# Four-layer graph network: x v in single fp32 matmuls, target scores by transposes, scratch in PSUM, new stage order

### What is the reference?

```python
# layer 0: masked attention
A = exp(8 * tanh((x@q) @ (x@k).T / sqrt(128) / 8)) * adj
x = layernorm(x + (A / A.sum(-1)) @ x @ v)
# layer 1: edge gates
x_h = elu(x @ Wi + bi)
a_src = x_h @ We[:H, 0];  a_tgt = x_h @ We[H:, 0]
e = sigmoid(a_tgt[:, :, None] + a_src[:, None, :] + be[0]) * mask(adj)
recv = elu(concat([e @ x_h, x_h * e.sum(-1)]) @ Wn + bn)
x = layernorm(x + concat([recv, x_h]) @ Wm + bm)
# layer 2: Chebyshev convolution with I, L and 2 L L - I, L made of adj; relu, layernorm
# layer 3: five steps of a gated unit (update z, reset r, candidate hv), layernorm
h = (1 - z) * h + z * tanh(adj-messages @ w5.T + (r * h) @ u5.T + biases)
```

### What does the change do?

It does five things. The product x v of layer 0 becomes one fp32 matmul for each tile of 128 nodes, from an fp32 copy of x turned, instead of three fp32r passes; ScalarE makes this copy into H, and VectorE's low part of x now waits for it. The target scores become the 130th column of w, so that they come out of the gates product, and four transposes of that column, repeated over 128 columns, spread them over the partitions; before, one fp32 matmul of 512 columns did it. The source bias of the edges moves from VectorE to ScalarE. The candidate of the gated unit and the exponentials of the two elu go to PSUM instead of SBUF. All four order lists are new.

```diff
 ORDER "tensor" (layers 0 and 1 only)
-        scores01.0 x0.3 query.2 scores01.1 scores23.0 scores01.2 scores23.1 query.3 mix.0 scores01.3 scores23.2 mix.1 scores23.3
-        mix.2 x1.0 mix.3 x1.1 xh.0 xh.1 x1.2 gates.0 edges.0 gates.1 xh.2 edges.1 gates.2 x1.3 edges.2 xh.3 agg.0 sums1.0
-        gates.3 self.0 agg.1 edges.3 sums1.1 agg.2 self.1 out1.0 sums1.2 self.2 agg.3 out1.1 sums1.3 self.3 out1.2 out1.3 x2.1
+        t4.3- scores01.1 x0.3 query.2 scores23.0 scores23.1 scores01.2 query.3 scores23.2 mix.0 scores01.3 mix.1 scores23.3
+        mix.2 x1.0 mix.3 x1.1 xh.0 xh.1 gates.0 x1.2 edges.0 xh.2 gates.1 edges.1 agg.0 x1.3 gates.2 sums1.0 xh.3 edges.2 self.0
+        agg.1 gates.3 edges.3 sums1.1 out1.0 self.1 agg.2 sums1.2 agg.3 self.2 out1.1 sums1.3 self.3 out1.2 out1.3 x2.1 x2.0
...
-        h_new = [E[s][:, 2, :] for s in range(SLOTS)]
+        h_new = [psA[s][:, :] for s in range(SLOTS)]
 ScalarE
             def stage_x0(s, r):
                 turn(s, r, "x0")
+                nc.scalar.copy(H[s][:, :], psA[s][:, :]).then_inc(copied[s], 1)
             def stage_xh(s, r):
-                nc.scalar.activation(U[s][:, 0:N], psB[s][:, :], ACT.Exp, bias=bi_sb[:, :]).then_inc(exp_done[s], 1)
+                nc.scalar.activation(psA[s][:, :], psB[s][:, :], ACT.Exp, bias=bi_sb[:, :]).then_inc(exp_done[s], 1)
             def stage_edges(s, r):
-                act.wait_ge(vector_done[s], VECTORS * r + VECTOR["src_bias"])
+                act.wait_ge(copied[s], COPIES * r + COPIED["w"])
+                nc.scalar.activation(src_bias[s][:, :].unsqueeze(2), xw[s][:, :, D:D + 1], ACT.Identity,
+                                     scale=0.5, bias=half_be[:, :]).then_inc(biased[s], 1)
+                act.wait_ge(biased[s], r + 1)
                 act.wait_ge(product[s], PRODUCTS * r + PRODUCT["tgt"])
             def stage_self(s, r):
-                nc.scalar.activation(U[s][:, 0:N], psA[s][:, :], ACT.Exp, bias=bn_sb[:, :]).then_inc(exp_done[s], 1)
+                nc.scalar.activation(psB[s][:, :], psA[s][:, :], ACT.Exp, bias=bn_sb[:, :]).then_inc(exp_done[s], 1)
 VectorE
             def stage_x0(s, r):
-                turn(s, r, "x0")
+                dve.wait_ge(copied[s], COPIES * r + COPIED["x0"])
+                lo_part(xT_lo[s][:, :], psA[s][:, :], xT_hi[s][:, :]).then_inc(xT_lo_ready[s], 1)
-            def stage_gates(s, r):
-                dve.wait_ge(copied[s], COPIES * r + COPIED["w"])
-                nc.vector.tensor_scalar(src_bias[s][:, :].unsqueeze(2), xw[s][:, :, D:DS], be_sb[:, :], 0.5,
-                                        ALU.add, ALU.mult).then_inc(vector_done[s], 1)
 TensorE
             def stage_query(s, r):
                 for t in range(TILES):
-                    c = slice(t * P, (t + 1) * P)
-                    last = three_pass(psA[s][:, t * D:(t + 1) * D], xT_hi[s][:, c], xT_lo[s][:, c], v_hi[:, :], v_lo[:, :])
+                    last = nc.tensor.matmul(psA[s][:, t * D:(t + 1) * D], H[s][:, t * P:(t + 1) * P], v_sb[:, :],
+                                            start=True, stop=True)
             def stage_edges(s, r):
-                pe.wait_ge(copied[s], COPIES * r + COPIED["w_last"])
-                nc.tensor.matmul(psB[s][:, :], tgt_rows[:, :], H[s][:, :], start=True, stop=True).then_inc(product[s], 1)
+                pe.wait_ge(copied[s], COPIES * r + COPIED["w"])
+                transpose_tiles(psB[s], lambda t: xw[s][:, t, D + 1:D + 2].to_broadcast([P, P])).then_inc(product[s], 1)
```

More of the change, by code:

```diff
@@ L38 @@
     "tensor": """
-        uh4.2- r4.2- t4.0- rh4.1- m4.3- v4.2- t4.1- x0.0 rh4.2- uh4.3- r4.3- x0.1 v4.3- t4.2- rh4.3- query.0 x0.2 query.1 t4.3-
-        scores01.0 x0.3 query.2 scores01.1 scores23.0 scores01.2 scores23.1 query.3 mix.0 scores01.3 scores23.2 mix.1 scores23.3
-        mix.2 x1.0 mix.3 x1.1 xh.0 xh.1 x1.2 gates.0 edges.0 gates.1 xh.2 edges.1 gates.2 x1.3 edges.2 xh.3 agg.0 sums1.0
-        gates.3 self.0 agg.1 edges.3 sums1.1 agg.2 self.1 out1.0 sums1.2 self.2 agg.3 out1.1 sums1.3 self.3 out1.2 out1.3 x2.1
@@ L43 @@
[L43 to L46, removed]
@@ L47 @@
-        rh2.1 v2.2 rh2.2 t2.0 v2.3 t2.1 rh2.3 m3.0 m3.1 t2.2 uh3.0 t2.3 r3.0 m3.2 uh3.2 uh3.1 v3.0 r3.1 m3.3 rh3.0 v3.1 rh3.1
-        uh3.3 r3.3 r3.2 t3.0 v3.3 v3.2 rh3.3 rh3.2 t3.1 m4.0 m4.1 t3.2 uh4.0 r4.0 uh4.1 v4.0 m4.2 r4.1 t3.3 rh4.0 v4.1
+        t4.0- m4.3- uh4.3- x0.0 uh4.2- r4.2- r4.3- v4.2- t4.1- rh4.2- v4.3- x0.1 rh4.3- query.0 t4.2- query.1 x0.2 scores01.0
+        t4.3- scores01.1 x0.3 query.2 scores23.0 scores23.1 scores01.2 query.3 scores23.2 mix.0 scores01.3 mix.1 scores23.3
+        mix.2 x1.0 mix.3 x1.1 xh.0 xh.1 gates.0 x1.2 edges.0 xh.2 gates.1 edges.1 agg.0 x1.3 gates.2 sums1.0 xh.3 edges.2 self.0
@@ new lines @@
+        agg.1 gates.3 edges.3 sums1.1 out1.0 self.1 agg.2 sums1.2 agg.3 self.2 out1.1 sums1.3 self.3 out1.2 out1.3 x2.1 x2.0
+        x2.2 cheb01.0 cheb01.1 x2.3 cheb01.2 cheb23.1 cheb01.3 cheb23.0 cheb23.2 cheb23.3 lap1.1 lap1.3 lap2.1 lap2.3 x3.0 m0.0
+        x3.1 uh0.0 m0.1 uh0.1 x3.2 r0.0 r0.1 m0.2 uh0.2 x3.3 v0.1 rh0.1 v0.0 rh0.0 r0.2 m0.3 v0.2 t0.0 t0.1 uh0.3 r0.3 rh0.2
+        m1.1 m1.0 v0.3 uh1.1 t0.2 rh0.3 r1.1 uh1.0 m1.2 r1.0 v1.1 t0.3 uh1.2 r1.2 v1.0 rh1.0 m1.3 v1.2 t1.0 rh1.1 rh1.2 m2.0
@@ L49 @@
+        uh1.3 r1.3 t1.1 t1.2 v1.3 m2.1 uh2.1 m2.2 r2.1 rh1.3 uh2.0 r2.0 v2.1 rh2.1 uh2.2 r2.2 t1.3 v2.0 t2.1 v2.2 rh2.2 m2.3
+        m3.1 uh2.3 r2.3 rh2.0 v2.3 t2.2 rh2.3 uh3.1 r3.1 t2.0 m3.2 m3.0 v3.1 rh3.1 uh3.2 r3.2 uh3.0 r3.0 t2.3 t3.1 v3.0 rh3.0
+        m3.3 v3.2 uh3.3 r3.3 rh3.2 v3.3 t3.0 m4.1 m4.0 rh3.3 uh4.0 t3.2 uh4.1 r4.1 r4.0 t3.3 v4.0 rh4.0 v4.1 rh4.1 m4.2
     """,
     "scalar": """
-        r4.3- x0.0 v4.3- rh4.3- x0.1 query.0 x0.2 query.1 scores01.0 query.2 x0.3 scores01.1 scores23.0 norm3.0- scores23.1
@@ L52 @@
[L52 to L59, removed]
@@ L60 @@
-        r3.2 split3.1 v3.2 rh3.2 t3.1 m4.0 v3.3 rh3.3 split3.2 t3.2 r4.0 m4.1 split3.3 v4.0 m4.2 t3.3 r4.1 rh4.0 v4.1 r4.2 rh4.1
-        m4.3 v4.2 rh4.2
+        t3.3- v4.1- rh4.1- m4.2- m4.3- r4.2- x0.0 r4.3- v4.2- rh4.2- x0.1 v4.3- query.0 rh4.3- query.1 x0.2 scores01.0
+        scores01.1 query.2 x0.3 scores23.0 norm3.0- scores01.2 scores23.1 query.3 norm3.1- scores23.2 norm3.2- scores01.3
+        scores23.3 norm0.0 norm3.3- x1.0 norm0.1 x1.1 xh.0 norm0.2 xh.1 gates.0 x1.2 edges.0 xh.2 gates.1 edges.1 norm0.3
@@ new lines @@
+        sums1.0 x1.3 gates.2 xh.3 edges.2 self.0 sums1.1 gates.3 edges.3 sums1.2 self.1 sums1.3 self.2 self.3 norm1.0 norm1.1
+        x2.1 x2.0 norm1.2 x2.2 norm1.3 cheb01.1 x2.3 cheb01.2 cheb01.0 cheb01.3 cheb23.0 cheb23.1 cheb23.2 cheb23.3 lap1.1
+        lap1.3 norm2.0 x3.0 norm2.1 x3.1 m0.0 norm2.2 m0.1 x3.2 r0.0 norm2.3 m0.2 r0.1 x3.3 v0.1 v0.0 rh0.0 r0.2 rh0.1 m0.3 t0.1
+        split0.1 t0.0 split0.0 v0.2 rh0.2 r0.3 m1.1 m1.0 t0.2 split0.2 v0.3 rh0.3 r1.1 r1.0 m1.2 t0.3 split0.3 v1.1 r1.2 v1.0
@@ L62 @@
+        rh1.0 t1.0 m1.3 rh1.1 v1.2 rh1.2 r1.3 t1.1 split1.1 split1.0 m2.0 t1.2 m2.1 split1.2 r2.1 m2.2 v1.3 rh1.3 r2.0 v2.1
+        rh2.1 t1.3 r2.2 t2.1 split2.1 split1.3 v2.0 v2.2 m2.3 rh2.2 m3.1 r2.3 rh2.0 t2.2 split2.2 v2.3 rh2.3 t2.0 split2.0 m3.2
+        r3.1 m3.0 v3.1 rh3.1 r3.0 r3.2 t2.3 split2.3 split3.1 v3.0 t3.1 rh3.0 m3.3 split3.0 r3.3 v3.2 t3.0 v3.3 rh3.2 m4.1 m4.0
+        split3.2 rh3.3 r4.1 r4.0 t3.2 v4.0 split3.3 rh4.0
     """,
     "vector": """
-        t2.3- m3.1- r3.0- r3.1- m3.3- m3.2- rh3.0- r3.3- rh3.1- r3.2- t3.0- t3.1- rh3.2- m4.0- t3.2- rh3.3- r4.0- m4.1- m4.2-
@@ L65 @@
[L65 to L72, removed]
@@ L73 @@
-        m2.1 t1.3 r2.0 m2.2 r2.1 m2.3 rh2.0 r2.2 r2.3 rh2.1 t2.0 rh2.2 t2.1 m3.0 rh2.3 t2.2
+        rh1.3- r2.0- rh2.1- t1.3- r2.2- t2.1- m2.3- rh2.2- r2.3- m3.1- rh2.0- t2.2- t2.0- m3.2- r3.1- m3.0- rh2.3- rh3.1- r3.0-
+        t2.3- r3.2- m3.3- rh3.0- t3.1- r3.3- t3.0- rh3.2- m4.1- m4.0- rh3.3- r4.1- r4.0- t3.2- rh4.0- t3.3- last.0- rh4.1- m4.2-
+        m4.3- spread3.0- r4.2- x0.0 r4.3- last.1- spread3.1- rh4.2- x0.1 query.0 last.2- rh4.3- query.1 spread3.2- last.3- x0.2
+        scores01.0 query.2 spread3.3- x0.3 scores23.0 scores01.1 scores01.2 query.3 scores23.1 sums0.0 scores23.2 spread0.0
@@ new lines @@
+        sums0.1 scores01.3 scores23.3 spread0.1 sums0.2 spread0.2 x1.0 sums0.3 x1.1 xh.0 spread0.3 xh.1 x1.2 edges.0 xh.2
+        edges.1 x1.3 sums1.0 xh.3 edges.2 self.0 sums1.1 edges.3 self.1 out1.0 spread1.0 sums1.2 self.2 sums1.3 out1.1 spread1.1
+        self.3 out1.2 spread1.2 out1.3 spread1.3 x2.0 x2.1 x2.2 cheb01.1 x2.3 cheb01.0 cheb01.2 cheb01.3 cheb23.0 cheb23.1
+        cheb23.2 cheb23.3 lap1.1 lap_lo.1 lap1.3 lap_lo.3 lap2.1 spread2.0 lap2.3 spread2.1 x3.0 spread2.2 x3.1 spread2.3 m0.0
@@ L74 @@
+        m0.1 x3.2 m0.2 r0.1 r0.0 x3.3 rh0.0 rh0.1 r0.2 m0.3 t0.1 t0.0 r0.3 rh0.2 m1.1 t0.2 m1.0 rh0.3 r1.0 m1.2 r1.1 t0.3 r1.2
+        rh1.0 t1.0 m1.3 rh1.1 rh1.2 t1.1 t1.2 r1.3 m2.1 m2.0 m2.2 r2.1
     """,
     "gpsimd": """
```

(54 more changed lines are left out.)

### What did one profiled run look like?

One profiled execution on the slowest core, in us unless ns is written; L12 is line 12 of the kernel. 1 busy time (PEld: TensorE's weight loads), 2 busy tenths in 40 slices (PEclk: granted clock), 3 DMA queues, 4 the chain that ended last, 5 costly groups with the idle time before them and its releaser, 6 DMA issues.

```text
span 1965.2 us, 26575 instructions
## 1 busy us (share of the span) xinstructions
PE 1839.3 (94%) x9419; PEld 1435.2 (73%) x9419; DVE 1370.4 (70%) x3054; ACT 1344.1 (68%) x2689; POOL 922.9 (47%) x1009
## 2 busy tenths in 40 slices
PE   2999999899998999889998999989999899999997
PEld 2767777777867778587785877858777677776775
DVE  6776668766687667876678666876667766677666
ACT  0756678576775768667685667856668566685666
POOL 2364445444364443744446444463443544545445
PEclk6999999999999999999999999999999999999998
DMA  2000001000010000100000000100001000000000
GB/s 71 23 1 1 1 1 44 1 1 1 6 38 1 1 1 12 33 1 1 1 17 28 1 1 0 44 1 1 1 1 44 1 1 1 1 23 1 1 1 23
DMA packets 13479, 20.94 MB, mean 11 GB/s; under 512 B 2720, under 2 KB 5024, under 8 KB 13216
## 3 DMA queue, kind: packets, MB, share of 16 engines
q1 hardware_dynamic: 10768, 18.68, 2.8%
q10 hardware_dynamic: 2576, 0.53, 0.1%
HBM read 10.82 MB, written 8.39 MB: 10 GB/s over the span
## 4 chain that ended last, share of the span: by engine, by line
PE 76%; DVE 12%; ACT 6%; POOL 3%; issue 2%; DMA 0%; DVEq 0%; SPq 0%; ACTq 0%; POOLq 0%
PE psA L1016 7%; PE psA L1017 7%; PE psA L1048 7%; PE psB L845 5%; PE psA L840 5%; PE psB L847 5%; PE psB L846 5%; DVE E L711 4%; PE psA L846 4%; PE psA L847 4%; PE psA L845 4%; PE psA L916 3%; PE psB L916 3%; PE psB L1042 2%; PE psB L1040 2%
## 5 line engine op out<-in xcount | busy, mean ns | idle before, releaser
L388 POOL TENSOR_TENSOR S<-S,H 128x512 f32<-128x512 f32 x160 | 210.4, 1315 | 365.0 <-ACT S L531 365.0
L383 POOL TENSOR_TENSOR xT_lo<-H,xT_hi 128x512 fp32r<-128x512 f32 x160 | 215.8, 1361 | 156.8 <-ACT xT_hi L539 109.8
L1016 PE MATMUL psA<-adjT_hi,nh_hi 128*128 128x512 f32 x640 | 266.1, 416 | 7.4 <-DVE nh_lo L637 6.7
L429 ACT ACTIVATE X<-X,shift,rstd 128x128 f32<-128x128 f32 x512 | 212.0, 508 | 65.1 <-POOL shift L359 64.7
L1017 PE MATMUL psA<-adjT_hi,nh_lo 128*128 128x512 f32 x640 | 252.7, 395 | 0.0
L794 DVE SCALAR_TENSOR_TENSOR E<-E,H 128x512 f32<-128x512 f32 x160 | 139.0, 873 | 128.5 <-ACT E L525 128.5
L354 POOL TENSOR_TENSOR neg_mean<-zero_cols,mv 128x4 f32<-128x4 f32 x128 | 43.0, 336 | 314.2 <-DVE mv L654 314.2
L529 ACT ACTIVATE E<-psB,z_bias 128x512 f32<-128x512 f32 x160 | 110.5, 691 | 81.5 <-PE psB L1042 81.5
L637 DVE TENSOR_TENSOR gT_lo<-psA,gT_hi 128x512 fp32r<-128x512 f32 x160 | 107.2, 682 | 78.1 <-ACT gT_hi L521 78.1
L1048 PE MATMUL psA<-E,u5T 128*128 128x512 f32 x320 | 161.0, 593 | 0.0
L1016 PEld LDWEIGHTS psA<-adjT_hi,nh_hi 128*128 128x128 f32 x640 | 120.3, 188 | 46.5 <-DVE nh_lo L637 17.1
(11 more groups left out here) (228 smaller groups left out, 5306.6 us busy)
## 6 DMA issues: line engine op xcount, KB each, us to landing
xin<-in_x SPq DMA_DIRECT2D x32, 256.0 KB, 3.0
out<-X SPq DMA_DIRECT2D x32, 256.0 KB, 2.0
E<-in_adj SPq DMA_DIRECT2D x1, 1024.0 KB, 6.1
E<-in_L_gnn_w_w SPq DMA_DIRECT2D x3, 128.0 KB, 6.4
E<-in_L_gnn_weight SPq DMA_DIRECT2D x1, 192.0 KB, 7.2
E<-in_L_gnn_u_w SPq DMA_DIRECT2D x2, 64.0 KB, 7.7
Wm_sb<-in_L_gnn_Wm ACTq DMA_DIRECT2D x1, 128.0 KB, 7.5
E<-in_L_gnn_q SPq DMA_DIRECT2D x1, 64.0 KB, 5.8
```

The source lines that it names most:

```text
L383: nc.gpsimd.tensor_tensor(xT_lo[s][:, :], H[s][:, :], xT_hi[s][:, :].bitcast(F32), ALU.subtract).then_inc(pool_done[s], 1)
L388: nc.gpsimd.tensor_tensor(kept[s], kept[s], H[s][:, :], ALU.mult).then_inc(pool_done[s], 1)
L429: last = nc.scalar.activation(X[s][:, t, :], X[s][:, t, :], ACT.Identity, scale=rstd[s][:, t:t + 1], bias=shift[s][:, t:t + 1])
L1016: nc.tensor.matmul(psA[s][:, :], hi, adjT_hi[:, m, :], start=(m == 0), stop=False)
```

### How fast was the old version?

| what | before |
|---|---|
| median of 3 runs | 1966.28 us (1962.49 to 1971.65) |
| the profiled execution's own time | 1967.26 us |
| its span | 1965.2 us |
| TensorE (PE) busy | 1839.3 us, 94% of the span |
| VectorE (DVE) busy | 1370.4 us, 70% |
| ScalarE (ACT) busy | 1344.1 us, 68% |
| GpSimd (POOL) busy | 922.9 us, 47% |
| granted TensorE clock, mean | 0.982 |
| chain of waits, share of the span | PE 76%, DVE 12%, ACT 6%, POOL 3%, issue 2% |
| PE busy in a steady stretch, 490 to 730 us | 230.20 of 240.00 us |

### What happened to the run time?

The kernel now needs 1.6% less time.

The changed kernel takes 1935.86 us (median, 1935.5 to 1936.16) where the kernel before takes 1965.89 us: 30.0 us less, a ratio of 0.984 with a 95% interval of 0.9819 to 0.9861.

The account below looks back on a forecast made before the run. The prediction took TensorE, busy 94% of the span, as the bound: 1966 us less 28 us of work leaving its stream and 6 us at the stops gave 1932 us, with a range of 1911 to 1954 us.

Parts of the forecast that it names:

- The saving in TensorE's stream: TensorE, 32 graphs: x v as single fp32 matmuls saves 12.8 us, target scores by four transposes 15.4 us, together 28 us.
- leaves the time nearly one for one: Whole kernel: TensorE is busy 94% of the span, so work leaving its stream shortens the time almost equally.
- the 6 us gained at the stops: Edge layer: source bias on ScalarE starts the edges' tanh earlier; net of waiting for w's later copy, about 6 us gained.
- the scratch in PSUM as nothing: Candidate and exponentials in PSUM: said to lie beside the TensorE bound, so given no gain or loss.
- the order as 15 us either way: New order lists of the stages: could move the time some 15 us faster or slower.
- The feared way to slower: Gates product directly ahead of edges: every graph stops TensorE 1.7 us for w's copy, 54 us not 13.7, ending near 1978 us.

### Why was the prediction right in size and wrong in some of its steps?

The forecast was 1932 us, and the kernel takes 1935.86 us, 30.0 us less than before.

**The main cause is the work taken from TensorE in layers 0 and 1, together with the new order of stages that lets the saving arrive.** Two runs show it. With both products made as before, x v in three passes and the target scores by one matmul, and everything else of the change kept, the kernel took 1958.4 us: 22.6 of the 30.0 us were lost. With the old order lists and every other part of the change, it took 1965.1 us: the whole gain was lost.

**The saving in TensorE's stream held.** The forecast said, from the starts of neighbouring matmuls, that x v in single fp32 matmuls saves 12.8 us and target scores by transposes save 15.4 us. The trace after shows 12.5 us (1.28 to 0.89 us a graph) and 13.8 us (0.86 to 0.43 us), 3.3 us in a round of four graphs.

**That it leaves the time nearly one for one held for most of it.** In rounds in which TensorE's clock stayed at its higher level, putting both products back lengthens a round from 233.9 to 236.6 us, all of it in layers 0 and 1 (from the round's first query product to its last product of layer 1): 2.7 us of the 3.3 us, or 21 us in eight rounds. The target scores alone make up 1.7 us of it, all that they saved, and x v alone 0.95 us of 1.56 us. Before the change such a round took 237.3 us, so order, scratch and bias add 0.7 us, and the whole change is 3.4 us a round or 27 us of the 31.3 us by which the profiled spans differ. Some 4.5 us more are low clock in two rounds of the profile before: in its first round the granted clock was 0.76 from 42 to 60 us, 0.86 after, and layers 0 and 1 took 84.7 us there, 79.4 us after; in its seventh the clock fell in these layers, which took 83.9 us instead of 82.0 us. The forecast had no term for either.

**The failed step is the 6 us gained at the stops.** The forecast held that with the source bias on ScalarE the copies of w come earlier, by more than the later copy costs. ScalarE's 37.0 us of waiting for the bias did vanish (its wait for the target scores grew from 4.2 to 7.5 us), but ScalarE then stood longer elsewhere (55.2 us for GpSimd's sum of the edges, 27.2 us before), and TensorE stands 13.2 us ahead of the target scores, 13.7 us before. TensorE's stops in total went from 114 to 113 us. So an engine's wait that goes away is no gain until the wait of the bounding engine behind it shrinks.

**Counting the scratch in PSUM as nothing, and the order as 15 us either way, was wrong as a reading of the kernel.** That the sum came out close all the same is luck in this part: each of the two costs more by its absence than the forecast gave it. With the old order lists TensorE's waits rose by 20 us, since the shortened stretch of layers 0 and 1 was then held by the other engines' chains: in rounds without a fall of the clock it took 82.4 us, and 82.0 us in the kernel before, which has the same order and more work for TensorE. With the scratch moved back to SBUF the kernel took 1986.8 us, 51.0 us more. And with only the new order put on the kernel before, it took 2027.4 us, 60.8 us slower than before. The new order lays VectorE's first update of h beside work of GpSimd in about 120 of 160 cases (64 before). That costs nothing when the candidate is in PSUM (0.69 us each) and 0.6 us each when it is in SBUF (1.28 us against 0.68 us), and TensorE's wait for the new h then grows from 2.4 to 23.5 us. That is why the new order pays only together with the scratch. With it, the order turns the stream's saving into time instead of stops.

**The feared way to slower did not come about.** It was that each graph's edges stop TensorE by 1.7 us for the copy of w. The longest such stop in the changed kernel is 1.1 us, and only 16 of the 32 stages show a marked one; ahead of the first graph's target scores the new list puts another graph's transposes, which cover most of the wait for the copy. With the old order lists the same stop reached 2.1 us and 21.2 us in total, so the fear was nearer the truth for that order.

What stays open: the source bias on ScalarE was not put back by itself, nor was the scratch in PSUM tried alone in the old order. The 8 us that remain with both products put back are not divided among order, scratch and bias, and 0.7 us a round explains only some 5.5 of them. Where the two fifths of x v's saving that do not arrive are lost was not followed, nor what makes the clock fall in one round and not in another.

### What carries over to other kernels?

Where one engine is busy 94% of the time, price a change by the start-to-start times in its stream, but take from the stretch where the work is removed whether other engines' chains can follow; if not, the saving turns into stops until the order of the stages is made anew. Busy share does not tell these apart: TensorE was 92 to 94% busy in every kernel here, from 1936 to 2027 us, in part because short stops hide in overlapping records. Its share of the chain that ended last says more: 79% in the changed kernel, 61% with the scratch back in SBUF and 57% with the new order alone. A new order and a new place for a tile should be tested together and each alone: the new order without the new place cost 51 us from the changed kernel and 61 us from the kernel before. And losses of a few us are compared by rounds with the same clock, since the medians alone put 10.3 and 9.0 us on x v and the target scores here, and the rounds 0.95 and 1.7 us each, 7.6 and 13.8 us in eight.

### What did the runs show of the hardware?

A VectorE instruction with two SBUF inputs of 128 x 512 fp32 (the first update of h) takes 0.68 us by itself and about 1.3 us while GpSimd works on SBUF; with one of the inputs and the output in PSUM it takes 0.69 us in both cases (121 overlapping and 39 other updates). The second update, with one input in PSUM and its output in SBUF, takes 0.69 us in all 160 cases too. The elu's clamp, with its one input in SBUF, took 0.39 us at best and 0.83 us on average in the new order with the scratch in SBUF, and 0.68 us from PSUM. So PSUM as a source is slower for that instruction when VectorE is alone, but was not lengthened beside GpSimd.

The Trainium skill states (GPSIMD Engine Reference, Specifications) that GpSimd shares its SBUF interfaces with VectorE, with contention for VectorE instructions that have two SBUF inputs or run in a 2-port mode. The traces agree: 1.28 us beside GpSimd against 0.68 us without.

TensorE showed 1810.4 us busy in the new order and 1819.9 us in the old one, for the same 9355 instructions, whose records add to 3388 and 3386 us. The Trainium skill says (Trainium Kernel Development and Optimization, Performance Expectations) that matmul busy time is a bad metric of the distance to the limit, because matmuls are pipelined; these two numbers agree: the longer busy time belongs to the slower kernel and holds no more work.

A single fp32 matmul with 128 moving columns cost about as much as two of the three fp32r passes: its eight records for four tiles took 0.89 us, twelve fp32r passes 1.28 us. A transpose of a column repeated over 128 columns cost the same as an ordinary one, about 0.11 us each.

TensorE's granted clock fell from 1.00 to 0.50 for a few us in some rounds. With both products back, layers 2 and 3 of a round and the start of the next took 155.7 us with such a fall and 154.7 us without.
